# First stage of a four-layer graph kernel: separate passes, four accumulators at once, and the symmetric sum on VectorE

## The diff under test

The support tiles get four banks, and the first four tiles of `aq` are accumulated at once, in step with the splits of the adjacency matrix; the rest have a bank each as they come free. VectorE takes over the symmetric add from GpSimd and four of the eleven absolute row sums from ScalarE. The low parts of `r_s`, the layer norms and the low parts of x become three passes. The folds use three banks, and their evictions stand between ScalarE's scalings of x.

```diff
-        FOLD_BANK = (0, 1, 6, 7, 0, 1)
+        FOLD_BANK = (5, 6, 7, 5, 6, 7)
+        SUP_BANK = (0, 1, 6, 7)
+        FIRST = 4
+        AQ_BANK = (2, 3, 4, 5, 6, 7, 0, 1, 2, 3, 4)
+        ASUM_ACT = 7
...
# GpSimd
-            def sym_at(t, b, buf, n):
-                pool.wait_ge(ld_nat[buf], 16 * n)
-                nc.gpsimd.tensor_tensor(nat_buf[buf], nat_buf[buf], at_raw[:, t, :], ALU.add).then_inc(pool_add, 1)
-                pool.wait_ge(pool_add, t + 1)
-                d = nat_buf[buf][:, bass.ts(t, P)]
-                nc.gpsimd.tensor_tensor(d, d, ident2[:], ALU.add).then_inc(sym_ready, 1)
...
# ScalarE
-                for t in range(a, b):
+                for t in range(a, min(b, ASUM_ACT)):
                     nc.scalar.activation(r_at[:, 1, t, :], at_raw[:, t, :], ACT.Abs,
                                          accum_out=asum[:, t:t + 1]).then_inc(asum_ready, 1)
...
-            def sym_hi(t, b, buf, n):
+            for t in range(T):
                 act.wait_ge(sym_ready, t + 1)
-                act.wait_ge(at_lo, t + 1)
...
-            for n in range(FOLDS):
+            def fold_out(n):
                 src = ps[:, FOLD_BANK[n], :]
                 act.wait_ge(fold_ps, n + 1)
...
+            for t in range(6):
+                x1_hi(t)
+            fold_out(0)
+            for t in range(6, 9):
+                x1_hi(t)
+            fold_out(1)
+            for t in range(9, T):
+                x1_hi(t)
+            for n in range(2, FOLDS):
+                fold_out(n)
...
# VectorE
-                ch(v.tensor_scalar(pre[:, b, :], ps[:, b, :], c(C_Q), 0.0, ALU.mult, ALU.max))
+                ch(v.tensor_scalar(pre[:, b, :], ps[:, SUP_BANK[t % 4], :], c(C_Q), 0.0, ALU.mult, ALU.max))
...
+            def abs_sum(t):
+                dve.wait_ge(ld_at[[a <= t < b for a, b in GROUPS].index(True)], 16)
+                v.tensor_reduce(asum[:, t:t + 1], at_raw[:, t, :], AX_X, ALU.add,
+                                apply_absolute_value=True).then_inc(asum_dve, 1)
             Q_AHEAD = 4
-            for t in range(Q_AHEAD):
-                quantise(t)
-            dve.wait_ge(asum_ready, T)
+            quantise(0)
+            abs_sum(7)
+            quantise(1)
+            abs_sum(8)
+            quantise(2)
+            abs_sum(9)
+            abs_sum(10)
+            dve.wait_ge(asum_ready, ASUM_ACT)
+            dve.wait_ge(asum_dve, T - ASUM_ACT)
...
+            def symmetric(t):
+                b = t % 4
+                dve.wait_ge(ld_nat[b], 16 * (t // 4 + 1))
+                ch(v.tensor_tensor(nat_buf[b], nat_buf[b], at_raw[:, t, :], ALU.add))
+                d = nat_buf[b][:, bass.ts(t, P)]
+                v.tensor_tensor(d, d, ident2[:], ALU.add).then_inc(sym_ready, 1)
+
             dve.wait_ge(at_lo, T)
-            dve.wait_ge(q_ready, T)
+            symmetric(0)
+            for t in range(T):
+                if t + 1 < T:
+                    symmetric(t + 1)
+                dve.wait_ge(s_hi, t + 1)
+                v.scalar_tensor_tensor(out=r_s[:, t, 1, :], in0=nat_buf[t % 4], scalar=c(SIGH), in1=r_s[:, t, 0, :],
+                                       op0=ALU.mult, op1=ALU.subtract).then_inc(s_lo, 1)
...
-            def ln0(t, b, buf, n):
-                dve.wait_ge(s_hi, t + 1)
-                v.scalar_tensor_tensor(out=r_s[:, t, 1, :], in0=nat_buf[buf], scalar=c(SIGH), in1=r_s[:, t, 0, :],
-                                       op0=ALU.mult, op1=ALU.subtract).then_inc(s_lo, 1)
-                ch = Chain(dve, dve_ln0, t * K0)
...
-            tiles4(dve, ln0)
...
+            for t in range(T):
+                ln0(t)
+            for t in range(T):
+                x1_lo(t)
...
# TensorE
-                b = t % 2
-                if t >= 2:
-                    pe.wait_ge(q_ready, t - 1)
+                b = SUP_BANK[t % 4]
+                if t >= 4:
+                    pe.wait_ge(q_ready, t - 3)
...
-            def aq(t, b):
-                if later(t):
-                    pe.wait_ge(aq_read, t - 1)
+            for j in range(T):
+                pe.wait_ge(q_ready, j + 1)
+                pe.wait_ge(at_lo, j + 1)
+                for t in range(FIRST):
+                    for part in range(2):
+                        last = mm(ps[:, AQ_BANK[t], :], r_at[:, part, j, bass.ts(t, P)], q[:, j, :],
+                                  start=(j == 0 and part == 0), stop=(j == T - 1 and part == 1))
+                    if j == T - 1:
+                        last.then_inc(aq_done, 1)
+            for t in range(FIRST, T):
+                if t >= 8:
+                    pe.wait_ge(aq_read, t - 7)
                 for j in range(T):
-                    if isinstance(t, int) and t == 0:
-                        pe.wait_ge(at_lo, j + 1)
                     for part in range(2):
-                        last = mm(ps[:, 2 + b, :], r_at[:, part, j, bass.ts(t, P)], q[:, j, :],
+                        last = mm(ps[:, AQ_BANK[t], :], r_at[:, part, j, bass.ts(t, P)], q[:, j, :],
                                   start=(j == 0 and part == 0), stop=(j == T - 1 and part == 1))
                 last.then_inc(aq_done, 1)
-            tiles(pe, aq)
...
             for n in range(FOLDS):
-                if n == 4:
-                    pe.wait_ge(fold_ready, 2)
+                if n < 3:
+                    pe.wait_ge(aq_read, FOLD_BANK[n] - 1)
+                else:
+                    pe.wait_ge(fold_ready, n - 2)
...
             pe.wait_ge(s_lo, T)
+            pe.wait_ge(aq_read, T)
+            pe.wait_ge(fold_ready, 4)
```

More of the change, by code:

```diff
@@ L218, in build @@
         wsum_in, wsum_out = sem("wsum_in"), sem("wsum_out")
-        asum_ready, amax_in, amax_out = sem("asum_ready"), sem("amax_in"), sem("amax_out")
+        asum_ready, asum_dve, amax_in, amax_out = sem("asum_ready"), sem("asum_dve"), sem("amax_in"), sem("amax_out")
         deg_ready = sem("deg_ready")
@@ L229, in build @@
         ay_done, ay_read, x2_ready = sem("ay_done"), sem("ay_read"), sem("x2_ready")
-        pool_add = sem("pool_add")
         dve_d = sem("dve_d")
-        dve_a, dve_ln0, dve_ln1 = sem("dve_a"), sem("dve_ln0"), sem("dve_ln1")
+        dve_a, dve_ln1 = sem("dve_a"), sem("dve_ln1")
         stored = sem("stored")
@@ L316, in last_tiles @@
             return run
[L318 to L326, removed]
         @block.sync
@@ L443, in _ @@
             nc.gpsimd.tensor_tensor(bqk[:], bcol[:, 5:5 + KD], bcol[:, 9:9 + KD], ALU.mult).then_inc(bqk_ready, 1)
-            def sym_at(t, b, buf, n):
-                pool.wait_ge(ld_nat[buf], 16 * n)
-                nc.gpsimd.tensor_tensor(nat_buf[buf], nat_buf[buf], at_raw[:, t, :], ALU.add).then_inc(pool_add, 1)
-                pool.wait_ge(pool_add, t + 1)
-                d = nat_buf[buf][:, bass.ts(t, P)]
-                nc.gpsimd.tensor_tensor(d, d, ident2[:], ALU.add).then_inc(sym_ready, 1)
-            tiles4(pool, sym_at)
             pool.wait_ge(scale2_in, 1)
@@ L495, in _ @@
                 nc.scalar.activation(r_at[:, 0, t, :], at_raw[:, t, :], ACT.Copy, scale=c(SIG)).then_inc(at_hi, 1)
-            def sym_hi(t, b, buf, n):
+            for t in range(T):
                 act.wait_ge(sym_ready, t + 1)
-                act.wait_ge(at_lo, t + 1)
[L500 to L505, removed]
-            for n in range(FOLDS):
+                nc.scalar.activation(r_s[:, t, 0, :], nat_buf[t % 4], ACT.Copy, scale=c(SIGH),
+                                     accum_out=dcol[:, t:t + 1]).then_inc(s_hi, 1)
+            def fold_out(n):
                 src = ps[:, FOLD_BANK[n], :]
@@ L519, in _, with x1_hi @@
             act.wait_ge(deg_ready, 1)
-            def x1_hi(t, b):
+            def x1_hi(t):
                 act.wait_ge(x1_ready, t + 1)
                 nc.scalar.activation(r_xs[:, 0, t, :], r_x[:, t, :], ACT.Copy,
-                                     scale=dcol[:, bass.ts(t, 1)]).then_inc(xs_hi, 1)
-            tiles(act, x1_hi)
+                                     scale=dcol[:, t:t + 1]).then_inc(xs_hi, 1)
+            for t in range(6):
[8 more added lines that the diff above has]
+                fold_out(n)
             act.wait_ge(fold_stored[0], 16 * 3)
@@ L794, in _ @@
             ch(v.tensor_scalar(c(CY), c(RSIG), Y_SCALE / (X_SCALE * X_SCALE), None, ALU.mult))
+            quantise(3)
+            dve.wait_ge(const_ready, 5)
             for t in range(T):
@@ L802, in _ @@
                     quantise(t + Q_AHEAD)
-            dve.wait_ge(at_lo, T)
-            dve.wait_ge(q_ready, T)
+            dve.wait_ge(q_ready, T)
+            def symmetric(t):
[4 more added lines that the diff above has]
+                v.tensor_tensor(d, d, ident2[:], ALU.add).then_inc(sym_ready, 1)
+            dve.wait_ge(at_lo, T)
+            symmetric(0)
[5 more added lines that the diff above has]
+                                       op0=ALU.mult, op1=ALU.subtract).then_inc(s_lo, 1)
             LN_CHAINED = 3 + 7
@@ L818, in _ @@
```

(34 more changed lines are left out.)

## The program it belongs to

```python
def L0(x, adj, weight, ...):                  # x: 1354 x 512, adj: 1354 x 1354, weight: 512 x 512
    weight_q = weight_quant((weight - mean) / std)           # 7 levels
    support  = relu(act_quant(x) @ weight_q)                 # x quantised to 15 levels
    return adj @ act_quant(support)                          # scale factors left out
def L1(x, adj):
    a = (adj + adj.T) * 0.5 + I
    dinv = a.sum(1) ** -0.5
    return adj @ (dinv[:, None] * a * dinv[None, :]) @ x     # Coefficient2 is adj in this kernel
x = layernorm(x + L0(x, adj, ...))
x = layernorm(x + L1(x, adj, adj))
x = layernorm(x + L2(x, adj, ...))            # graph attention, 8 heads, and an MLP
x = layernorm(x + L3(x, adj, ...))            # attention; its Wq and Wk are folded into one matrix
```

## The kernel as it stood

| | us |
|---|---|
| measured, median of 3 | 1028.61 |
| span of the profiled execution | 1028.3 |
| PE busy | 938.6 (91%) |
| DVE busy | 754.3 (73%) |
| ACT busy | 410.0 (40%) |
| POOL busy | 90.5 (9%) |

### Its profile

How to read it: one execution, slowest core, us unless ns; L and a number is a source line. 1 busy time by engine, 2 the same in 40 slices (tenths; PEclk the granted TensorE clock), 3 DMA queues, 4 the chain that set the end, 5 groups by cost and what they waited for, 6 DMA issues and landing times.

```text
span 1028.3 us, 16475 instructions
## 1 busy us (share of the span) xinstructions
PE 938.6 (91%) x6107; PEld 634.6 (62%) x6107; DVE 754.3 (73%) x1434; ACT 410.0 (40%) x408; POOL 90.5 (9%) x57
## 2 busy tenths in 40 slices
PE   2887679999999977999999999999999899999994
PEld 1332234444454536999999999999454566556541
DVE  5699985541555459999999999996689457677674
ACT  4932111311112115777777777777532131211210
POOL 0137530000000025000000000000000000000000
PEclk9998989899999996999999999999999999999996
DMA  9613212000421122000000000000000001112110
GB/s 371 260 65 130 84 56 80 23 0 1 149 82 59 49 104 75 29 1 29 29 2 28 27 0 27 0 0 22 33 1 0 1 28 48 65 37 74 38 48 16
DMA packets 17355, 55.83 MB, mean 54 GB/s; under 512 B 2123, under 2 KB 3019, under 8 KB 17310
## 3 DMA queue, kind: packets, MB, share of 16 engines
q1 hardware_dynamic: 17310, 55.22, 14.8%
HBM read 51.35 MB, written 3.87 MB: 54 GB/s over the span
## 4 chain that ended last, share of the span: by engine, by line
PE 75%; DVE 14%; issue 6%; ACT 3%; DMA 1%; DVEq 0%; POOL 0%
PE ps L1340 21%; PE ps L1268 19%; PE ps L1221 16%; PE ps L1353 10%; PE ps L1383 2%; DVE r_at L799 2%; ACT r_at L491 1%; PE ps L1484 1%; PE ps L1236 1%; DVE r_x L815 1%; PE ps L1199 1%; DVE bns L810 1%; DVE rv L722 1%; PE ps L1406 1%; DVE pre L827 1%
## 5 line engine op out<-in xcount | busy, mean ns | idle before, releaser
L1340 PE MATMUL ps<-r_s,r_st 128*128 (+1 forms) x1936 | 228.1, 274 | 0.0
L1340 PEld LDWEIGHTS ps<-r_s,r_st 128*128 128x128 f32 x1936 | 225.5, 194 | 0.0
L985 DVE SCALAR_TENSOR_TENSOR r_at<-r_at,es_pair 128x1354 f32<-128x1354 f32 x88 | 147.1, 1672 | 9.8 <-ACT r_at L590 3.9
L578 ACT ACTIVATE r_st<-ps 128x1408 f32<-128x1408 f32 x88 | 118.3, 1345 | 81.3 <-PE ps L1353 81.3
L988 DVE CUSTOM_DVE_ANT_0 r_at<-r_at,r_s 128x1354 f32<-128x1354 f32 x88 | 140.6, 1597 | 3.8
L1268 PE MATMUL ps<-r_y,r_s 128*128 (+3 forms) x924 | 107.1, 277 | 0.8 <-DVE r_s L1100 0.8
L1268 PEld LDWEIGHTS ps<-r_y,r_s 128*128 128x128 f16 x924 | 69.0, 98 | 38.1 <-DVE r_s L1100 1.0
L1268 PE MATMUL ps<-r_at 128*128 128x512 f16 x363 | 82.6, 387 | 3.1 <-DVE r_at L1130 3.1
L1210 PE MATMUL ps<-r_xs,r_at 128*128 128x512 f16 x242 | 61.5, 417 | 24.6 <-DVE pre L827 18.4
L1221 PE MATMUL ps<-r_xs,r_s 128*128 128x512 f16 x363 | 81.3, 388 | 1.8 <-DVE r_xs L848 1.8
L1221 PE MATMUL ps<-r_y,r_at 128*128 128x512 f16 x363 | 80.0, 379 | 0.0
(11 more groups left out here) (224 smaller groups left out, 1097.9 us busy)
## 6 DMA issues: line engine op xcount, KB each, us to landing
r_st<-in_adj_dram SPq DMA_DIRECT2D x22, 677.0 KB, 3.9
r_s<-in_adjT_dram SPq DMA_DIRECT2D x3, 2112.0 KB, 19.4
r_at<-e_dst_rows SPq DMA_DIRECT2D x8, 677.0 KB, 3.8
r_st<-in_adj_dram SPq DMA_DIRECT2D x6, 704.0 KB, 4.0
r_xs<-in_adj_dram SPq DMA_DIRECT2D x5, 704.0 KB, 4.0
r_y<-in_xT_dram SPq DMA_DIRECT2D x4, 704.0 KB, 8.3
r_x<-in_x_dram SPq DMA_DIRECT2D x1, 2816.0 KB, 27.6
out_dram<-r_x SPq DMA_DIRECT2D x10, 256.0 KB
```

The source lines that it names most:

```text
L578: nc.scalar.activation(PT[:, s % 2, :], ps[:, b:b + 3, :].rearrange("p b i -> p (b i)")[:, 0:NP], ACT.Copy).then_inc(pt_ready, 1)
L985: ch(v.scalar_tensor_tensor(out=G[:, b, :], in0=drow[:, hh, 0, :], scalar=es_pair[:, s:s + 1], in1=drow[:, hh, 1, :], op0=ALU.add, op1=ALU ...
L1340: last = mm(ps[:, bank, c0:c0 + HW], PT[:, s % 2, bass.ts(j, P)], Wh[:, j, bass.ts(h, 1), :].rearrange("p h d -> p (h d)"), start=(j == 0) ...
```

## On the chip

New time over old: 0.9874, so faster.

The changed kernel takes 1013.98 us in the median (five runs, 1011.74 to 1029.81 us) against 1028.61 us before. The ratio is 0.9874, 95% interval 0.9838 to 0.9911: 14.6 us less by the medians. The ratios in this document leave out executions that took over 1.5% longer than the fastest of the same kernel.

The account below looks back on a forecast made before the run. VectorE was taken to bound the stretch before the second graph product. Support 68, splits 76, symmetric phase 120, degree chain 123, norms 167, last steps 173 us, 8 us earlier than before: 1020 us, between 1009 and 1029 us.

Parts of the forecast that it names:

- degree chain: Step between the symmetric phase and the norms: an estimate of 3 us, ending at 123 us.
- most of eleven: Symmetric-matrix tiles whose low split GpSimd's add was said to stretch; the change would take away about 2.6 us each.
- VectorE stays the limit: Before the second graph product: work freed on TensorE mostly becomes waiting, as VectorE is given more instructions.
- Folds of 23.6 us stand on the path, and two thirds of them go between the norms.: Weight folds behind the first adjacency product, 157.44 to 181.04 us before; TensorE would do two thirds between norms.
- support ends: End of the support stage: 0.512 us a pass, 12.28 us for 24, so four banks end it near 68 us.
- to the end of the adjacency splits: Four low splits on VectorE behind the support, 1.81 us each alone, ending at 76 us.
- symmetric adds and splits: VectorE's adds, diagonals and low splits of the symmetric matrix: 11 x (1.7 + 0.3 + 1.81) plus start, ending at 120 us.
- eleven norms: Layer norms on VectorE behind all splits: eleven of 4.04 us, ending at 167 us.
- last scaling and fold: Last ScalarE steps and last fold before the second product: an estimate of 6 us, ending at 173 us.
- The symmetric phase: Per tile on VectorE: 1.7 us add, about 0.3 us diagonal, 1.81 us split, eleven times, plus start.
- A restart of TensorE at a lower clock may eat a part.: TensorE after its waits: a lower granted clock could eat a part of the gain; no size given.
- The other side, 1049 us,: VectorE near the contended rate, 2.6 us more per split: second product about 202 us; over 2% slower given 0.05.

## Looking back

### Why the prediction was right, and where its terms were off

The prediction was 1020 us, 8 us less than before, because the second graph product would start at 173 us instead of 181.04 us. It came to 1013.98 us, and the product starts at 164.35 us. The sign and the mechanism held; the gain was under-sized.

**Main cause.** GpSimd's adds held VectorE, which sets the pace of this stage. A split of the symmetric matrix that starts with an add of GpSimd ends 1.49 us after the add and takes 4.64 us; alone it takes 1.68 us. Added up instruction by instruction, ten of the eleven adds held VectorE 2.4 to 3.1 us each and one 0.6 us, an estimate of 28 us in all; done on VectorE, the adds and their diagonals take 11 x (1.62 + 0.29) = 21 us. With the add alone moved, VectorE's busy time ahead of the second product fell from 140.73 to 131.48 us in spite of these 21 us. Moving only the add to VectorE in the kernel before gave 1017.59 us (ratio 0.9889); undoing only this in the changed kernel gave 1028.1 us (ratio 1.0003). Where the time went, in one execution of each kernel:

| | before, us | add alone moved, us | changed, us |
|---|---|---|---|
| adjacency splits end | 82.54 | 74.22 | 71.68 |
| last norm ends | 167.33 | 155.98 | 156.62 |
| second product starts | 181.04 | 168.55 | 164.35 |

From the first row to the second the whole change gains nothing (84.8 us before, 84.9 us after): there the adds on VectorE, and the degree chain that now stands ahead of the norms, cost what the held instructions had. It gains 10.9 us ahead of it and 6.0 us behind it, where the folds lie. The prediction looked for the hold in "most of eleven" splits of the symmetric matrix; six of them were held, while three of the eleven adds fell on the quantising and the adjacency splits and one on a norm.

**"VectorE stays the limit."** Right. TensorE waits 14.47 us for VectorE's first norm in the changed kernel, and with two support banks instead of four the second product starts just 0.25 us later (the kernel took 1011.89 us).

**"Folds of 23.6 us stand on the path, and two thirds of them go between the norms."** Right, and it is a condition rather than a gain of its own. With the folds behind the last norm again, the changed kernel took 1028.75 us. But in the kernel before the folds had already run beside the last norms: the last norm ended at 167.3 us, the folds at 179.2 us. With the add alone moved, norms end at 156.0 us, and the product starts at 168.55 us. Row sums, separate passes, banks and overlap together bring only the rest, 4.2 us, read from one execution of each kernel.

**The sum, term by term:**

| step | predicted length, us | measured, us |
|---|---|---|
| support ends (time, not length) | 68 | 61.3 |
| to the end of the adjacency splits (4 x 1.81 is 7.2) | 8 | 10.4 |
| symmetric adds and splits | 44 | 38.4 |
| degree chain | 3 | 2.9 |
| eleven norms | 44 | 43.7 |
| last scaling and fold | 6 | 7.7 |
| second product starts (time) | 173 | 164.35 |

Two terms carry the error. The support pass was put at 0.512 us, from a stretch of the kernel before in which the granted clock was 0.83 in the window 60 to 70 us. At a granted clock of 1.00 it takes 0.432 us (35.46 us for 82). The support was also not what ends the splits: from 41.4 to 71.7 us VectorE goes from one instruction to the next without a wait, and the splits end 4.3 us earlier than the forecast. The symmetric phase was put at 3.81 us a tile, plus a start of 2.1 us, about one add, which the eleven tiles already hold. The step is 3.46 us, less than the three durations together (1.62 + 0.29 + 1.68 = 3.59 us), as each instruction starts a little before the one ahead is done.

**"A restart of TensorE at a lower clock may eat a part."** It did, a little. The last two folds ran in windows with granted clocks of 0.83 and 0.66 and took 5.29 and 5.66 us, where the kernel before took 3.60 and 3.71 us: the last one, 1.95 us longer, is on the path, which covers the tail's miss of 1.7 us.

**The other side, 1049 us,** asked for adds and splits at the held rate on VectorE. With no add left on GpSimd none was held; every split took 1.68 to 1.69 us.

### What to carry to other kernels

Before giving work to an idle GpSimd, lay its timeline beside VectorE's: here most adds held VectorE 2.4 to 3.1 us, more than the 1.9 us of doing them there. Compare the durations of one VectorE instruction across the trace; a spread from 1.68 to 4.6 us for one shape is the sign. Look also at what starts the other engine's work: here each split freed the buffer whose reload, 4.0 us later, let the next add begin on top of the next split. And before a part of a change is credited, undo it alone and also do it alone: two parts here took the whole gain with them when undone, but one of them made three quarters of it when done alone (12.5 of 16.7 us, by the start of the second product).

### What the runs showed of the hardware

Whether an add on GpSimd holds VectorE depends on VectorE's operands. An instruction with two SBUF inputs waits for GpSimd's add to end (4.64 us instead of 1.68 us), and so does a one-input float32 scaling of a 128x512 tile in SBUF (3.40 us instead of 0.55 us). Not all are held: the norm's first step, with one input in PSUM, from 92.52 us in the kernel before, takes 0.75 us in the middle of an add that runs from 91.20 to 95.63 us, and the statistics step behind it 0.69 us as ever. GpSimd's and VectorE's timelines there, with the split ahead of that norm:

```profile
91.20 4.43 POOL L448 TENSOR_TENSOR r_st<-r_st,r_s 128x1408 f32<-128x1408 f32 x1 [3.84 <-DMA r_st<-in_adj_dram]
...
90.92 1.68 DVE L823 SCALAR_TENSOR_TENSOR r_s<-r_st,cs,r_s 128x1408 f16<-128x1408 f32 x1
...
92.52 0.75 DVE L827 SCALAR_TENSOR_TENSOR pre<-ps,cs,r_x 128x512 f32<-128x512 f32 x1
93.30 0.69 DVE L810 BATCH_NORM_STATS2 bns<-pre 128x6 f32<-128x512 f32 x1
```

The hold goes both ways. Here the split began first and took its own 1.68 us; the add took 4.43 us instead of 3.16 us and ended 3.03 us after the split. With the adds put back on GpSimd in the changed kernel, GpSimd's 128x128 add took 1.72 us beside a split, and 0.46 us at 92.27 us without one. The Trainium skill, page "GPSIMD Engine Reference", section "Specifications", says that GpSimd shares its SBUF interfaces with VectorE and contends with instructions that have two SBUF inputs or run in a two-port mode; the trace agrees for two SBUF inputs, where the instruction waits for the add as a whole; which mode the one-input scaling ran in no run here shows. The Trainium skill, page "GPSIMD Engine Reference", section "Engine selection", advises VectorE for elementwise adds, GpSimd being about twice as slow; here 3.16 us against 1.62 us.

TensorE's clock can stay low in a stretch without a gap. At the start of the attention heads the profiled execution of the changed kernel went on at half clock, 1.2 GHz, from about 370 to 415 us, also where TensorE was busy all the time. Stretches of that execution (window, us, then busy time and instructions of PE, PEld, DVE, ACT and POOL, the granted clock, DMA share and GB/s):

```profile
370.00:380.00 10.00, 5.21 (x24) 4.84 (x25) 9.92 (x9) 4.08 (x3) 10.00 (x5) 0.50 0.45 151
380.00:390.00 10.00, 10.00 (x49) 10.00 (x49) 9.87 (x13) 6.85 (x5) 2.10 (x1) 0.50 0.00 0
390.00:400.00 10.00, 10.00 (x50) 10.00 (x50) 7.77 (x10) 2.65 (x2) 0.00 (x0) 0.50 0.00 0
400.00:410.00 10.00, 10.00 (x50) 10.00 (x48) 3.20 (x4) 4.90 (x4) 0.00 (x0) 0.50 0.01 2
410.00:420.00 10.00, 10.00 (x66) 10.00 (x65) 5.21 (x7) 3.94 (x4) 0.00 (x0) 0.69 0.00 0
```

The kernel with two support banks, at the same place:

```profile
370.00:380.00 10.00, 3.17 (x14) 2.80 (x15) 9.91 (x9) 3.49 (x3) 10.00 (x5) 0.50 0.54 183
380.00:390.00 10.00, 10.00 (x82) 9.95 (x80) 9.87 (x13) 6.54 (x6) 1.58 (x1) 0.87 0.01 2
390.00:400.00 10.00, 10.00 (x94) 10.00 (x93) 9.87 (x13) 8.50 (x7) 0.00 (x0) 1.00 0.01 2
```

Before both, TensorE was partly idle for some 20 us; then it was busy all the time. One rose to full clock within 10 us, the other took some 35 us, and their spans are 1009.1 and 1023.2 us with second products that start 0.25 us apart. When TensorE starts the ninth group of transposes there, the slower execution is 15.0 us behind (421.33 against 406.31 us), which is about the difference of the spans. What decides it is not settled by these runs. It is why a span of one execution is a poor measure of a change of 1%, and why the start of the second product was compared instead.
